# Table of tiles built at the tail of the attention stage, packed expert numbers, an 11-step combining chain and 4 KB stores in a five-stage kernel

**Profiler page.** One profiled execution on the slowest core, in us unless ns is written; L12 is line 12 of the kernel. 1 busy time (PEld: TensorE's weight loads), 2 busy tenths in 40 slices (PEclk: granted clock), 3 DMA queues, 4 the chain that ended last, 5 costly groups with the idle time before them and its releaser, 6 DMA issues. The chain is left out here.

```text
span 1445.6 us, 33299 instructions
## 1 busy us (share of the span) xinstructions
PE 1062.6 (74%) x7597; PEld 894.5 (62%) x7598; DVE 906.0 (63%) x4088; ACT 812.0 (56%) x2068; POOL 883.7 (61%) x962
## 2 busy tenths in 40 slices
PE   0788999832988888999999829999999934644100
PEld 0567888731877777888888727777777823543100
DVE  3599999833866566677777737899797730012222
ACT  0798999811445444655555427888788613544100
POOL 1378888862776666066666667677775660057776
PEclk9998999855999999999999959999999755555555
DMA  4323444415676666555555245444441106879643
GB/s 181 126 77 118 156 146 153 147 49 146 178 204 187 179 184 193 172 183 178 182 181 156 67 144 148 151 124 127 123 133 53 46 27 110 154 152 218 171 126 115
DMA packets 232368, 204.80 MB, mean 142 GB/s; under 512 B 93348, under 2 KB 174248, under 8 KB 231976
## 3 DMA queue, kind: packets, MB, share of 16 engines
q1 hardware_dynamic: 173576, 144.45, 34.5%
q0 software_dynamic: 25088, 44.09, 10.2%
q10 hardware_dynamic: 33568, 14.68, 4.4%
HBM read 89.74 MB, written 104.99 MB: 135 GB/s over the span
## 5 line engine op out<-in xcount | busy, mean ns | idle before, releaser
L944 POOL DMA_INDIRECT y_d<-yo,y_row x144 | 137.8, 957 | 121.4 <-DVE y_row L1111 52.1
L1697 POOL DMA_INDIRECT ye<-yb_d,slot x128 | 125.9, 983 | 125.1 <-DMA yb_d<-yb_s 86.4
L1018 PEld LDWEIGHTS bank<-w_s,hidT 128*128 128x128 f32 x1152 | 148.9, 192 | 41.0 <-issue 32.2
L1018 PE MATMUL bank<-w_s,hidT 128*128 x1152 | 156.3, 279 | 17.3 <-issue 12.0
L928 POOL DMA_INDIRECT xe_d<-x1s,ix x128 | 130.2, 1017 | 57.2 <-issue 29.8
L1314 POOL DMA_INDIRECT sorted_d<-sx,slot x128 | 124.5, 973 | 62.0 <-issue 34.8
L1762 DVE TENSOR_TENSOR oe<-ye,rows_b 128x512 f32<-128x512 bf16 x32 | 22.3, 697 | 216.7 <-DMA ye<-yb_d,slot 216.7
L1049 ACT ACTIVATE gate<-bank 128x256 f32<-128x256 f32 x288 | 94.7, 380 | 103.2 <-PE bank L998 76.0
L1307 POOL DMA_INDIRECT yg<-y_d,slot x128 | 123.6, 965 | 45.6 <-issue 36.3
L480 POOL DMA_INDIRECT xe_d<-xn,ix x128 | 128.2, 1002 | 36.6 <-issue 27.7
L1092 DVE COPY hidT<-bank 128x512 f32<-128x512 f32 x144 | 99.5, 691 | 77.3 <-PE bank L1007 71.4
(11 more groups left out here) (258 smaller groups left out, 2973.1 us busy)
## 6 DMA issues: line engine op xcount, KB each, us to landing
xg<-xe_d SPq DMA_DIRECT2D x288, 66.0 KB
y_d<-yo SPq DMA_DIRECT2D x72, 128.0 KB
sorted_d<-zeros SPq DMA_DIRECT2D x32, 288.0 KB
xa<-in_xt_dram SPq DMA_DIRECT2D x32, 256.0 KB
xd<-in_xt_dram SPq DMA_DIRECT2D x32, 256.0 KB
x_d<-xo SPq DMA_DIRECT2D x32, 256.0 KB
x1s<-x_d SPq DMA_DIRECT2D x32, 256.0 KB
sgn_d<-sg SPq DMA_DIRECT2D x32, 256.0 KB
```

Source lines behind the costliest of these rows:

```text
L944: pool.indirect_dma_start(y2_d, bass.IndirectOffsetOnAxis(ap=y_row[:, r, k:k + 1], axis=0), yo[:, r, k, :], None).then_inc(y2_sc[r], 16)
L1018: last = mm(by[:, k * P:(k + 1) * P], hidT[:, r % 4, k, c * P:(c + 1) * P], w3_s[:, bass.ds(experts[k], 1), c, :].rearrange("p a c -> p (a ...
L1697: pool.indirect_dma_start(ye[:, t % 8, j, :], None, yb_d, bass.IndirectOffsetOnAxis(ap=slot1[:, t * G + j:t * G + j + 1], axis=0)).then_in ...
```

**Timings so far.**

| what | value |
|---|---|
| median of 3 runs | 1453.05 us |
| profiled execution, its own time | 1447.37 us |
| its span in the trace | 1445.6 us, mean granted clock 0.846 |
| busy: PE, PEld, DVE, ACT, POOL | 1062.6, 894.5, 906.0, 812.0, 883.7 us |
| 830 to 1085 us (combining): PE, POOL busy of 255 us | 225.5, 184.1 us (191 POOL instructions) |
| 1205 to 1300 us (last stage): PE, ACT, POOL busy of 95 us | 52.2, 49.3, 19.4 us; DMA 0.82 |
| 1300 to 1380 us (last stage): PE, ACT, POOL busy of 80 us | 20.6, 19.3, 61.0 us; DMA 0.81 |
| gathers of the last stage, `ye`, L1697 on POOL | 128, mean 983 ns; POOL's one longest wait for a store of `yb_d` 86.4 us |

**Task.**

```python
x = x + gat(norm(x))        # one graph attention head: softmax(mask(leaky(s1 + s2))) @ (h @ W)
x = x + moe(norm(x))        # 16 experts, top 2 by softmax(x @ gate_w + gate_b):
                            #   silu(x @ w1[e]) * (x @ w2[e]) @ w3[e], hidden 256, weighted sum of 2
x = x + conv2(norm(x))      # (x + relu(gc(relu(gc(x))))) * 0.5, gc = x @ w_loop + adj @ (x @ w_neigh) + b
x = x + binary(norm(x))     # sign(x) @ sign(sum over e of gate[e] * weight[e]) * scale, gate = (sigmoid(..) > 0.5)
```

**Modification.** Seven edits:

- The block that made the table and the pads is gone. Its work stands behind the loops of the attention stage's block, on the same engines: the table on DVE, PE and ACT, the pads' stores on SP; POOL clears the pads before its loop.
- The calls of `end_stage` (free the semaphores, all engines meet) behind the constants, the attention, the table's stage and the combining stage go; a block's own end, where its engines meet, is left there. `end_stage` stays behind the expert stage and the last one.
- The partial sums of the binary weights (`wsum_lo`, `wsum_hi`) move from the constants to the start of the expert stage on DVE.
- `tile_expert` holds two experts a word; PE loads half as many words and takes them apart with `&` and `>>`.
- The combining stage has its longest lag at 11 steps instead of 13, and other orders on each engine; on POOL the scatter runs 17 groups behind the gather instead of 19, and behind it in a turn.
- The load of `block_pat` goes from the combining stage's end (SP queue) to the last stage's start (ACT queue).
- A store of the last stage writes 16 rows (4 KB) in a row from each partition; DVE works out the matching row numbers for the gathers in 5 operations.

```diff
-        end_stage()
         scope.pop().close()                       # behind the constants
...
-                for g in range(4):                # constants, DVE
-                    n = 1 << g
-                    v.tensor_tensor(wsum_lo[:, n:2 * n, :], wsum_lo[:, 0:n, :],
-                                    wgt_s[:, g, :].unsqueeze(1).to_broadcast([P, n, P]), ALU.add)
-                    link.then(v.tensor_tensor(wsum_hi[:, n:2 * n, :], wsum_hi[:, 0:n, :],
-                                              wgt_s[:, 4 + g, :].unsqueeze(1).to_broadcast([P, n, P]), ALU.add))
...
+                pool.memset(pads[:, :, :], 0.0).then_inc(r_pad, 1)      # attention, POOL, ahead of its loop
+                pool.wait_ge(r_pad, 1)
+                pool.tensor_copy(pads[:, :, P].bitcast(I32), pad_id[:, :]).then_inc(r_pad, 1)
...
+                wait_done(dve, a_kept, NG - 1)                          # attention, DVE, behind its loop
+                dve.wait_ge(r_fin, 1)
                 link = Links(dve, r_v)
                 link.then(v.tensor_tensor(weighed[:, :], top[:, :, 1], top[:, :, 0], ALU.subtract))
...
-                    v.tensor_scalar(tile_expert[:, EX0 + k * TP:EX0 + (k + 1) * TP], psum[1 + 2 * k][0:1, 0:TP], float(E0 - 1), None, ALU.min)
+                    v.tensor_scalar(one_expert[:, k * TP:(k + 1) * TP], psum[1 + 2 * k][0:1, 0:TP], float(E0 - 1), None, ALU.min)
...
+                twos = one_expert[:, :].rearrange("o (t k) -> o t k", k=TE)
+                link.then(v.scalar_tensor_tensor(tile_expert[:, EX0:EX0 + TP], twos[:, :, 1], float(E0), twos[:, :, 0], ALU.mult, ALU.add))
...
-                        got = load_indices(nc, tile_expert[0:1, bass.ds(EX0 + (at8(q, 0) + first) * TE, n * TE)], E0)
-                        held.update({first + k: got[k * TE:(k + 1) * TE] for k in range(n)})
+                        got = load_indices(nc, tile_expert[0:1, bass.ds(EX0 + at8(q, 0) + first, n)], E0 * E0)
+                        held.update({first + k: (got[k] & (E0 - 1), (got[k] >> 4).with_bounds(min_val=0, max_val=E0 - 1)) for k in range(n)})
...
-                steps(sp, [(0, load), (6, store_x)], NG)                # combining
+                steps(sp, [(2, load), (9, store_x)], NG)
...
-                wait_done(sp, c_out, NG - 1)
-                sp.dma_start(block_pat[:, :].unsqueeze(2), ...).then_inc(c_bp, 16)
-                sp.wait_ge(c_bp, 16)
...
-                steps(pool, [(21, scattered), (19, scatter), (0, gather)], NG, ring=NG)
+                steps(pool, [(0, gather), (17, scatter), (19, scattered)], NG, ring=NG)
...
-                steps(pe, [(13, sum_blocks), (13, same), (4, second), (3, neigh1), (12, count_up), (13, look_up), (2, tr), (9, tr4), (4, neigh2), (12, turn), (2, spread), (9, gates)], NG)
-        end_stage()
+                steps(pe, [(11, sum_blocks), (11, same), (3, second), (11, look_up), (10, count_up), (7, tr4), (2, neigh1), (3, neigh2), (10, turn), (1, spread), (1, tr), (7, gates)], NG)
...
+                act.dma_start(block_pat[:, :].unsqueeze(2), ...).then_inc(b_bp, 16)     # last stage, ACT, first
...
-                    act.dma_start(yb_d[bass.ds(t * (TG * P), TG * P), :].rearrange("(k p) o -> p k o", p=PB),
+                    act.dma_start(yb_d[bass.ds(t * (TG * P), TG * P), :].rearrange("(p k) o -> p k o", p=PB),
                                   yb_s[:, r, :, :]).then_inc(b_st[r], 16)
```

More of the change, by code:

```diff
@@ L26 @@
 DL = 5
-EX0 = 10
+EX0 = 5
 ROWS = (E0 + 1) * REGION
@@ L254, in build @@
         scope.append(ExitStack())
-        wsum_lo = sb("wsum_lo", [P, 16, P])
-        wsum_hi = sb("wsum_hi", [P, 16, P])
+        wgt_s = sb("wgt_s", [P, E1, P])
         s_ld, s_pc, s_vc, s_mm = sem("const_loaded"), sem("pool_consts"), sem("vector_consts"), sem("const_mm")
@@ L262, in build @@
         scope.append(ExitStack())
-        wgt_s = sb("wgt_s", [P, E1, P])
         b2_part = sb("b2_part", [3, 3, P], BF16)
@@ L321, in _ @@
                               first_i[0:1, :, :].rearrange("p k e -> p (k e)").unsqueeze(1).to_broadcast([1, G, 2 * E0]))
-                v.memset(wsum_lo[:, 0, :], 0.0)
-                v.memset(wsum_hi[:, 0, :], 0.0)
                 link.then(v.tensor_copy(count_bf[:, :], count_i[:, 0:256]))
@@ L360, in build @@
         w12_hi, w12_lo, w3_s = sb("w12_hi", [P, E0, 2 * HID], F32R), sb("w12_lo", [P, E0, 2 * HID], F32R), sb("w3_s", [P, E0, HID // P, P])
-        tile_expert, tile_row, pad_row = sb("tile_expert", [1, EX0 + 2 * TP + 24], I32), sb("tile_row", [1, 2 * TP + 8], I32), sb("pad_row", [1, 2, E0], I32)
+        tile_expert, tile_row, pad_row = sb("tile_expert", [1, EX0 + TP + 12], I32), sb("tile_row", [1, 2 * TP + 8], I32), sb("pad_row", [1, 2, E0], I32)
         top = sb("top", [P, BATCH, 2])
         closer = sb("closer", [P, E0])
+        pads = sb("pads", [P, 2 * E0, RX])
         w12_s = w12_lo[:, :, :].bitcast(F32)
@@ L391, in build @@
         OW = 2 * E0
+        r_v, r_mm, r_exp, r_pad, m_pad = sem("table_v"), sem("table_mm"), sem("table_exp"), sem("pads_set"), sem("pads_stored")
+        spare = xe_d[E0 * REGION:(E0 + 1) * REGION, :].rearrange("(k p) f -> p k f", p=P)
+        weighed = sb("weighed", [P, BATCH])
+        counted, need_i, need, ends = sb("counted", [P, 2, E0]), sb("need_i", [P, 2, E0], I32), sb("need", [P, 2, E0]), sb("ends", [P, 2, E0])
+        gap, weigh = sb("gap", [2 * E0, 1]), sb("weigh", [2 * E0, 2, 2], F16)
+        endcol, inside = sb("endcol", [2 * E0, 2]), sb("inside", [2 * E0, TP], F16)
+        first_tile, one_expert = sb("first_tile", [1, 2, TP]), sb("one_expert", [1, 2 * TP])
+        final = psum[2][:, (G - 1) * OW:G * OW].rearrange("p (k e) -> p k e", k=2)
+        r_fin = sem("last_ranks")
         def cols(j):
@@ L426, in _ @@
                 steps(sp, [(1, load_a), (14, store), (2, load_d)], NG, ring=8, turns=4)
+                sp.wait_ge(r_v, 2)
+                where = [w for e in range(0, E0, 8) for w in load_rows(nc, pad_row[0:1, 0, e:e + 8], (E0 + 1) * REGION - P)]
+                sp.wait_ge(r_pad, 2)
+                alone(sp, ticks["sync"])
+                for e in range(E0):
+                    sp.dma_start(xe_d[bass.ds(where[e], P), :], pads[:, e, :]).then_inc(m_pad, 16)
+                for half in range(2):
+                    at = half * (REGION // P - E0)
+                    sp.dma_start(spare[:, at:at + E0, :], pads[:, E0:, :]).then_inc(m_pad, 16)
+                sp.wait_ge(m_pad, 16 * (E0 + 2))
                 for r in range(8):
@@ new lines, in _ @@
+                dve.wait_ge(r_fin, 1)
+                link = Links(dve, r_v)
+                link.then(v.tensor_tensor(weighed[:, :], top[:, :, 1], top[:, :, 0], ALU.subtract))
+                v.tensor_copy(pad_row[0:1, 0, :], final[0:1, 0, :])
+                link.then(v.tensor_scalar(pad_row[0:1, 1, :], final[0:1, 1, :], -1.0, float(-P), ALU.mult, ALU.add))
+                link.then(v.tensor_tensor(counted[:, :, :], final, first_rank_b[:, :, :], ALU.subtract))
+                link.then(v.tensor_scalar(need_i[:, :, :], counted[:, :, :], float(P - 1), None, ALU.add))
@@ new lines, in _ @@
+                link.then(v.tensor_scalar(need_i[:, :, :], need_i[:, :, :], P.bit_length() - 1, None, ALU.arith_shift_right))
+                link.then(v.tensor_copy(need[:, :, :], need_i[:, :, :]))
+                v.tensor_scalar(closer[:, :], need[:, 0, :], float(P), float(-REGION), ALU.mult, ALU.add)
+                for k in range(2):
+                    last = v.tensor_tensor_scan(ends[:, k, :], need[:, k, :], need[:, k, :], 0.0, ALU.add, ALU.max)
+                link.then(last)
+                v.tensor_scalar(first_tile[:, 0, :], count[0:1, 0:TP], float(P), None, ALU.mult)
@@ new lines, in _ @@
+                v.tensor_scalar(first_tile[:, 1, :], count[0:1, 0:TP], float(-P), float(REGION - P), ALU.mult, ALU.add)
+                v.memset(tile_expert[:, 0:EX0], 0)
+                v.memset(tile_expert[:, EX0 + TP:], 0)
+                link.then(v.memset(tile_row[:, 2 * TP:], 0))
+                dve.wait_ge(r_mm, 1)
+                for c in range(2):
+                    last = v.tensor_copy(endcol[:, c:c + 1], psum[0][0:2 * E0, c * P:c * P + 1])
+                link.then(last)
+                v.tensor_scalar(inside[:, :], count[0:2 * E0, 0:TP], endcol[:, 0:1], None, ALU.is_ge)
@@ new lines, in _ @@
+                v.tensor_copy(weigh[:, 0, :], side_f[:, :])
+                link.then(v.tensor_scalar(gap[:, :], endcol[:, 1:2], side_f[:, 1:2], float(REGION // P), ALU.mult, ALU.add))
+                link.then(v.scalar_tensor_tensor(gap[:, :], endcol[:, 1:2], -1.0, gap[:, :], ALU.mult, ALU.add))
+                link.then(v.scalar_tensor_tensor(gap[:, :], endcol[:, 1:2], side_f[:, 1:2], gap[:, :], ALU.mult, ALU.add))
+                link.then(v.tensor_scalar(weigh[:, 1, :], side_f[:, :], gap[:, 0:1], None, ALU.mult))
@@ new lines, in _ @@
+                dve.wait_ge(r_exp, 1)
```

(65 more changed lines are left out.)

**Outcome.**

| | before | after |
|---|---|---|
| median | 1452.07 us (4 runs, 1451.07 to 1457.04) | 1413.13 us (4 runs, 1410.37 to 1413.76) |
| span of the profiled execution | 1445.6 us | 1410.9 us |
| mean granted clock | 0.846 | 0.854 |
| DMA packets | 232368 | 201647 |

A forecast was written before the change was run, and what follows sets the result against it. Stages don't overlap, so hand-overs are wholly path; PE bounds attention and experts, POOL's indirect transfers combining and the last stage's second half. Terms sum to -33 us, giving 1420 us, between 1402 and 1439.

The forecast's parts named there:

- the hand-over from attention to experts: Between attention and expert stages: table and pads' stores run beside POOL's last scatters, expert stage starts near 332; about -16 us.
- Packed expert numbers: TensorE's loads of expert numbers in the expert stage, two a word: -1 us.
- The hand-over from combining to the last stage: From POOL's last scatter to the first matmul: pattern load runs beside the first transposing loads; about -4 us.
- Combining: Combining stage: two steps less fill and drain; POOL bounds the middle, so only its waits can shrink; -6 us.
- The prediction's way to a slower kernel: Combining's tighter lags make PE, ACT, DVE wait for each other: 1.5 us in 32 groups, +48, so 1474 us; slower 0.07.
- Constants: Weight sums on DVE, nothing else running, move to the expert stage's start, where DVE waits anyway; about -4.5 us.
- the last stage: Last stage: 4 KB stores can take away little; -2 us.
- a reckoning of the gathers: Last stage from 1274 us on: 128 gathers of 983 ns, 0.3 us between them, need 164 us; 166 pass.

**Why the prediction came out right, and which steps did not.**

Predicted were 1420 us, within 1402 to 1439; measured were 1413.13. The sum came out near, -33 (its terms add up to -33.5) against -34.7 us in the traces and -38.9 between the medians, but two of its steps missed, one by 6 to 7 us too little and one by 4 us too much. That these misses offset each other is luck.

**The main cause.** The largest gain is the hand-over from attention to experts: the table of tiles and the stores of the pads now run beside the last scatters of the attention stage, not behind them. Of the two it is the stores that are the path: in the changed kernel the table was done at 315.0 us, ahead of POOL's last scatter (315.85), and SP waited for the stores' landing until 327.8. This hand-over fell from 29.26 to 12.38 us, 16.9 us, where 16 were forecast. With the table and the pads put back into a block of their own, and nothing else, it took 28.25 us, where kernels with the overlap took 13.4 to 13.6 on the same chip, and the kernel's ratio to the one before rose from 0.972 to 0.984. The extra meetings of all engines that the change drops count for about 1 us of this, by traces from two chips. Undone one at a time, four parts cost 14.8 us (this one), 8.3 (packed numbers), 7.7 to 10.1 (the combining stage's lists) and 3.7 us (4 KB stores); with 3.1 us net from the constants that makes 37.6 to 40.0 us, each part from single traces, where the medians differ by 38.9 and the traces by 34.7.

**Packed expert numbers: the mechanism was seen, the size was not.** The step "Packed expert numbers: -1 us" was sized from nothing; what would have sized it stood in the trace of before: 12.0 us of waits of TensorE ahead of the down projection that the profile calls "issue", and in TensorE's own queue, right ahead of that projection, 37 loads of expert numbers of 1907 ns in the median. The loads fell to 1164 ns, the waits to 0.7 us, and the expert stage from 484.55 to 477.25 us. With one number a word again the stage took 489.9 us where the same chip gave 481.4 to 481.9 with packed words, at nearly the same matmul time (442.8 and 443.6 us) and granted clock (0.98 and 0.99). So it is 8 us, the second or third largest term, and not 1. The wait itself shrinks by 11 to 13 us, but 3 to 5 of them turn into longer waits for tile loads.

**The hand-over from combining to the last stage: the step failed.** "Now the load runs beside the first transposing loads. About -4 us" was wrong. The stretch from POOL's last scatter to the first matmul was 15.85 us before and 16.13 after. The forecast took the pattern load and two meetings of all engines for a row of waits. But the path was an instruction DRAIN at the end of POOL's queue in the block, which the other engines wait for: it began 1.3 us after the last scatter and took 8.87 us before, and the pattern load landed 5.3 us ahead of its end. With the load put back ahead of the stage's end the DRAIN took 9.19 us as without it, the next stage still began 10.9 us after the last scatter, and the first matmul came 14.8 us after it (one execution, on another chip). So the load had been hidden. The terms of the 0.3 us are in the two traces: the meeting that went saves 0.9 us from the DRAIN's end to the first transposing load, the DRAIN is 0.3 us longer, and from that load's issue to the first matmul it takes 4.80 us beside the pattern load where it took 3.96.

**Combining: right.** -6 us were forecast, since POOL's transfers bound the middle and only its waits can shrink; the 6 itself was no sum of rows. -6.4 were measured, with POOL's waits for slots down from 24.2 to 15.9 us. With the old lists put back alone the stage took 348.9 us, against 338.8 to 341.2 with the new ones on the same chip (344.2 once on a third chip), so the term may be as large as 10. The prediction's way to a slower kernel, that PE, ACT and DVE with the tighter lists wait for each other in the same step, 1.5 us in each of 32 groups, did not come: the stage got shorter.

**Constants and the last stage: right in sum.** The constants fell by 5.4 us, where 4.5 were forecast; but the attention stage took 2.3 us longer, so the net is 3.1. At the fourth group's statistics the whole gain is there (38.51 against 43.82 us), at the fifth group's half of it is lost (46.46 against 49.03), in a stretch in which TensorE's matmuls run slower than before at the same step. POOL's clearing of the pads, new at this stage's start, is not the cause: with it moved out of the stage, the stage took 299.8 us, against 300.0 in the changed kernel and 299.1 to 300.5 in others with the clearing. The prediction has nothing else running beside the weight sums, but TensorE's products there ended at 12.24 us; that changes nothing in the sum. The sums cost nothing in their new place, as forecast. In the last stage -2 us were forecast, beside a reckoning of the gathers, and -1.9 measured, but ahead of them: the gathers stayed at 165 us (164.56 before, not the 166 that the prediction read), and the steps ahead of them lost 3.0 us with the 4 KB stores. With the 256 B rows put back alone this stretch took 71.1 us, against 67.3 to 67.6. The Trainium skill, DMA: Bandwidth & Descriptors, section Specifications, puts the least transfer for line rate at 512 B. The traces agree in direction, for ACT's queue moved the same 14.68 MB in 4.4% of the engines' time in rows of 256 B and 3.6% in rows of 4 KB.

**What to carry to other kernels.**

Ahead of all else, look at what stands between two stages: work that needs only the last counts of a stage can begin while its last stores drain, and here that was nearly half of the gain. When one term of a forecast has no row, look for waits that the profile leaves unexplained at the instruction concerned, and then at the register loads in that engine's own queue: 12 us of "issue" ahead of matmuls whose operand is picked by a loaded number were the price of loading it. Before work is moved off a hand-over, check that it is what ends the hand-over: at one end of a stage here POOL's DRAIN took 9 us, and hid a load for nothing.

**What the runs showed of the hardware.**

The combining stage's end takes long with no data moving. This is the changed kernel from 1152 to 1172 us in 40 equal slices of 0.5 us, the bytes moved in GB/s:

```profile
GB/s 74 0 69 5 0 74 0 65 9 0 0 0 0 0 0 0 0 0 0 0 0 0 0 0 0 0 0 0 0 0 0 9 131 114 34 282 291 200 136 282
```

Nothing moves from about 1156.5 to 1167.5 us, and POOL's last scatter ended at 1155.31. The next stage's first issue is at 1166.09. The time between is an instruction DRAIN in POOL's queue, from 1156.65 us on for 9.19 us; the other engines go on as it ends. POOL's DRAINs at the ends of the other blocks took 3.3 us behind the attention stage's 128 scatters, 3.7 us behind the expert stage, which also ends in scatters, and 0.05 us behind the constants, where POOL issues no transfer; the last stage's ended 3.3 us behind its last gather. The one of the combining stage goes with its lists: 8.86 and 8.87 us in the two traces with the old ones, 9.19 to 9.20 in the five with the new ones. What sets these lengths stays open.

A number that TensorE's own queue loads to pick a weight is not free. By the code, packing loads 209 words fewer. On one chip the 37 loads then took 46.8 us in place of 72.7, and the register work that takes the numbers apart 15.1 us more, so 10.9 us are saved; the wait that the profile calls "issue" shrank by 13.4 us. That is an estimate of 0.05 to 0.06 us a word, net.

An operation of VectorE was held while POOL cleared memory. With the clearing of the pads (3.6 us) beside it, as in the kernel before, the step of the table that writes `need_i` took 2.78 us and ended 0.03 us behind the clearing; in the changed kernel, with the pads cleared long ahead, it took 0.23 us:

```profile
325.79 2.78 DVE L829 TENSOR_SCALAR need_i<-counted 128x32 int32<-128x32 f32 x1
```

```profile
308.53 0.23 DVE L638 TENSOR_SCALAR need_i<-counted 128x32 int32<-128x32 f32 x1
```

With the table and the clearing put back into a block of their own it was 2.79 us again. It was not on the path, as the table was done before the last stores of the pads were issued (334.2 and 337.3 us in the kernel before).

In the attention stage's start, TensorE's first groups run at half of their later pace: eight matmuls of 128x128 (the product with W) took 2.07 us at 36.98 us in the changed kernel and 1.16 us at 44.16 us; before, 2.07 us at 41.09 and 1.16 us at 46.73 us. One starts 0.213 us after the other in the slow stretch and 0.112 us after it later. Though the changed kernel began 5 us earlier, the slow pace ended at about the same time: seven weight loads still took 1.62 us at 40.56 us in it, and 0.86 us at 44.30 us before. So more of its first work ran at the slow pace, and it is in this stretch that the earlier start loses half of its gain. The granted clock of these stretches reads 1.00 in both profiles, but the traces hold no clock record ahead of 43.05 us (changed) and 43.92 us (before), and the pace doubles just there. Where the granted clock is recorded as 0.50, the same eight matmuls are spaced 0.214 us (64.30 us, before) and 0.213 us (130.63 us, changed). So the slow pace is that of the lower of the two levels, 1.2 of 2.4 GHz. TensorE had begun its first group at 35.19 us in the changed kernel and at 39.29 us before; why the clock rose at almost the same time of the run in both stays open.
